# 16x64 attention on pairs of heads in row and column groups, with a matmul mask and inverses widened by GpSimd

**Profiler page.** The page is one execution under the profiler, slowest core; times in us unless marked ns, Lnnn a source line. Parts: engine busy times, 40 slices in busy tenths (PEclk is TensorE's granted clock), DMA queues, the critical chain, the costliest instruction groups (busy, mean ns, idle before and its releaser), DMA issues. The chain is left out here.

```text
span 3046.9 us, 41989 instructions
## 1 busy us (share of the span) xinstructions
PE 2401.9 (79%) x14291; PEld 1660.6 (55%) x14291; DVE 1916.2 (63%) x4688; ACT 1106.3 (36%) x2322; POOL 610.5 (20%) x880
## 2 busy tenths in 40 slices
PE   4677888799987977247999968468899998798992
PEld 2323444477763545135888855357788888244441
DVE  6579999444435536784767675637777777655523
ACT  3224445355543543214444424101222222155550
POOL 1123221000013200222323220114223321222100
PEclk9759999899996989668999988769999999599995
DMA  0043331200004200000000010110000000422210
GB/s 26 16 126 90 97 109 59 66 1 1 1 7 104 65 13 22 0 0 29 1 1 1 1 27 1 25 29 1 1 1 1 1 1 7 107 69 52 63 12 17
DMA packets 108911, 95.39 MB, mean 31 GB/s; under 512 B 61110, under 2 KB 96222, under 8 KB 105374
## 3 DMA queue, kind: packets, MB, share of 16 engines
q1 hardware_dynamic: 75422, 91.67, 11.5%
q10 hardware_dynamic: 33280, 1.05, 0.5%
HBM read 76.89 MB, written 14.81 MB: 30 GB/s over the span
## 5 line engine op out<-in xcount | busy, mean ns | idle before, releaser
L886 DVE TENSOR_REDUCE L_xattn_mx<-L_xattn_psS 128x1 f32<-128x512 f32 x512 | 326.2, 683 | 147.8 <-PE L_xattn_psS L1011 143.5
L569 ACT ACTIVATE L_attn_pr<-L_attn_psS,L_attn_negm 128x256 f32<-128x256 f32 (+1 forms) x512 | 201.3, 444 | 550.9 <-DVE L_attn_negm L398 550.8
L1126 ACT ACTIVATE L_xattn_PT<-L_xattn_psT 128x512 f32<-128x512 f32 x512 | 284.4, 598 | 171.6 <-PE L_xattn_psT L1023 164.3
L1037 PE MATMUL L_xattn_psO<-L_xattn_PT,L_xattn_V 128*32 128x256 f32 x2048 | 264.4, 404 | 41.9 <-DVE L_xattn_PT L897 41.9
L519 PE MATMUL L_attn_psO<-L_attn_V,L_attn_prT 128*128 128x65 f32 x1792 | 241.5, 277 | 45.1 <-DVE L_attn_prT L404 45.0
L496 PE MATMUL L_attn_psS<-L_attn_k,L_attn_q 128*128 128x256 f32 x1024 | 274.8, 392 | 2.6 <-ACT L_attn_pr L569 2.1
L1011 PE MATMUL L_xattn_psS<-L_xattn_KR,L_xattn_QR 72*128 72x512 bf16 x512 | 222.6, 439 | 53.8 <-DVE L_xattn_mx L886 29.6
L519 PEld LDWEIGHTS L_attn_psO<-L_attn_V,L_attn_prT 128*128 128x128 f32 x1792 | 229.7, 199 | 50.2 <-DVE L_attn_prT L404 48.7
L397 DVE TENSOR_REDUCE L_attn_mx<-L_attn_psS 128x2 f32<-128x512 f32 x256 | 176.6, 690 | 112.8 <-PE L_attn_psS L496 111.5
L496 PEld LDWEIGHTS L_attn_psS<-L_attn_k,L_attn_q 128*128 128x128 f32 x1024 | 193.6, 196 | 51.7 <-issue 26.2
L1841 DVE TENSOR_TENSOR L_ffn_wt<-L_ffn_act,L_ffn_cw 128x512 f32<-128x512 f32 x128 | 88.4, 692 | 185.3 <-ACT L_ffn_act L1958 172.8
(11 more groups left out here) (540 smaller groups left out, 4514.9 us busy)
## 6 DMA issues: line engine op xcount, KB each, us to landing
L_xattn_KR<-L_xattn_k_parts SPq DMA_DIRECT2D x96, 192.0 KB
L_xattn_floor_w<-L_xattn_staged_floor SPq DMA_DIRECT2D x8, 2048.0 KB, 8.1
L_xattn_QR<-L_xattn_q_parts SPq DMA_DIRECT2D x32, 288.0 KB
L_xattn_k_parts<-L_xattn_ks SPq DMA_DIRECT2D x48, 128.0 KB, 2.7
L_xattn_ctxT<-in_ctx SPq DMA_DIRECT2D x24, 192.0 KB, 2.4
L_attn_QR<-L_attn_q_parts SPq DMA_DIRECT2D x16, 288.0 KB
L_attn_KR<-L_attn_k_parts SPq DMA_DIRECT2D x48, 96.0 KB
L_xattn_q_parts<-L_xattn_qs SPq DMA_DIRECT2D x48, 64.0 KB, 2.5
```

The source lines that it names most:

```text
L569: ins = nc.scalar.activation(pr[n % 3][:, t, 0:width], psS[n % 2][:, t, 0:width], ACT.Exp, bias=negm[:, n % 4, t:t + 1], scale=SCALE)
L886: nc.vector.reduce_max(mx[:, b % 2, u, hd:hd + 1], psS[n % 2][:], AX.X).then_inc(s_used, 1)
L1037: ins = nc.tensor.matmul(psO[r:r + HW, g % 2], V[b % NV][:, kt, n % H], PT[(n * NU + kt // 2) % NPT][:, kt % 2], start=(kt == 0), stop=(kt ...
L1126: nc.scalar.activation(PT[i % NPT][:], psT[i % NPS][:], ACT.Exp).then_inc(exp_ready, 1)
```

**Starting point.**

- median of 3 runs: 3055.58 us (3050.69 to 3059.39)
- profiled execution, its own time: 3048.61 us, span 3046.9 us
- granted TensorE clock, mean of the span: 0.871
- busy over the span: PE 79%, VectorE 63%, ScalarE 36%, GpSimd 20%
- `L2_attn`, 1600 to 1700 us: PE 95%, VectorE 70%, ScalarE 46%, GpSimd 29%, clock 0.98
- `L2_attn`, 1500 to 1700 us: 66 heads
- `L3_attn`, 2300 to 2400 us: PE 95%, VectorE 78%, ScalarE 24%, GpSimd 30%, clock 0.97
- `L3_attn`, 2100 to 2500 us: 97 heads
- copy of turned probabilities (L404), one: 546 ns causal, 679 ns in `L3_attn`
- exponential of 128 columns (L569), one: 368 ns

**Reference program.**

```python
# L2_attn (causal); x is [8, 256, 128], layer-normalised
q = (x @ Wq).reshape(B, N, H, Dh).transpose(0, 2, 1, 3)
kv = x @ Wkv
k, v = ...                                   # halves of kv, as q
s = jnp.einsum('bhid,bhjd->bhij', q * scale, k)
gm = jax.lax.stop_gradient(jnp.max(s, axis=-1, keepdims=True))
p = jnp.where(causal_mask, 0.0, jnp.exp(s - gm))     # triu(1): later keys
num = jnp.einsum('bhij,bhjd->bhid', p, v)
out = num / (jnp.sum(p, axis=-1, keepdims=True) + 1e-08)
return out.transpose(0, 2, 1, 3).reshape(B, N, H * Dh) @ Wo + bo

# L3_attn
h = layernorm(x) * ln_scale + ln_bias
c_q, c_kv = h @ w_down_q.T, h @ w_down_kv.T          # 64 wide each
q, k, v = ...                                # up-projected from c_q, c_kv to 16 heads of 64
q, k = rope(q), rope(k)
attn = jax.nn.softmax(jnp.einsum('bhqd,bhkd->bhqk', q, k) * scale, axis=-1)
out = jnp.einsum('bhqk,bhkd->bhqd', attn, v)
out = out.transpose(0, 2, 1, 3).reshape(b, s, H * DH) @ w_out.T + residual
```

**Modification.** Only `layer_attention_heads64` is rewritten. A step is now a pair of heads, 64 steps a layer. Scores take 64 partitions of the array for each head of the pair, and the values write each head's output to its own 64 partitions of PSUM, with 256 queries as the moving side; this gives the output already turned. In `L2_attn` the mask is a bf16 matmul that adds -1e30 into the scores' bank after the maximum. The sums come from the exponential's accumulator; VectorE inverts them, GpSimd widens each inverse to 64 columns, PE turns that into PSUM, ScalarE copies the raw output to SBUF, and VectorE multiplies the two. The scores have three PSUM banks, the turned probabilities two, output and widened inverse share one. In `L3_attn` ScalarE instead of VectorE copies the turned probabilities, and the 64-row projections run as row pairs. The norm moves from VectorE to GpSimd, with `bn_aggr`, and the residual goes into x on GpSimd.

```diff
-            def maximum(n):
...
-            def normalise(n):
...
+            def widen(n):                                    # GpSimd
+                pool.wait_ge(inverted, n + 1)
+                wait(pool, r_ready, n - 2)
+                nc.gpsimd.tensor_copy(rinv[n % 3][:], inv[:, n % 4, :, :, None].to_broadcast((P, TB, 2, DH))).then_inc(rinv_ready, 1)
...
+            def maxima(n):                                   # VectorE
+                wait(dve, exp_ready, 2 * (n - 3))
+                for r in range(2):
+                    g = 2 * n + r
+                    dve.wait_ge(s_ready, g + 1)
+                    link.mark(nc.vector.reduce_max(mx[:, n % 4, :, r], psS[g % 3][:], AX.X))
+                link.wait()
+                nc.vector.tensor_scalar(negm[:, n % 4], mx[:, n % 4], -SCALE, None, ALU.mult).then_inc(negm_ready, 1)
+
+            def copy_turned(n):                              # VectorE if causal, else ScalarE
+                wait(dve, pv_done, n - 1)
+                for r in range(2):
+                    dve.wait_ge(p_turned, 2 * n + r + 1)
+                    nc.vector.tensor_copy(prT[n % 2][:, r, 0:WB], psT[r][:, 0:WB]).then_inc(prT_ready, 1)
+
+            def invert(n):
+                dve.wait_ge(exp_ready, 2 * n + 2)
...
+                nc.vector.reciprocal(inv[:, n % 4], ssum[:, n % 4]).then_inc(inverted, 1)
+
+            def combine(n):
...
+                dve.wait_ge(raw_ready, n + 1)
+                dve.wait_ge(r_ready, n + 1)
...
+                nc.vector.tensor_tensor(aoT[b % 2][:, j], raw[n % 2][:], psOR[:, 1], ALU.mult).then_inc(ao_ready, 1)
...
+            for n in range(FIRST, LAST):                     # order of VectorE
+                if 0 <= n - 3 < NN:
+                    combine(n - 3)
+                if causal and 0 <= n - 2 < NN:
+                    copy_turned(n - 2)
+                if 0 <= n < NN:
+                    maxima(n)
+                for group in slots[n]:
+                    for job in group:
+                        read(job)
+                if 0 <= n - 1 < NN:
+                    invert(n - 1)
...
+            def scores(n):                                   # PE
...
+                wait(pe, exp_ready, 2 * n - 1)
+                for t in range(TB):
+                    for r in range(2):
+                        g = 2 * n + r
+                        at = slice(r * DH, (r + 1) * DH)
+                        ins = nc.tensor.matmul(psS[g % 3][:, t], qk[b % 2][at, j, 0, t * P:(t + 1) * P], qk[b % 2][at, j, 1], start=(t == 0 or not causal), stop=True, skip_group_check=causal)
+                        if t == TB - 1:
+                            ins.then_inc(s_ready, 1)
+
+            def block_later(n):
...
+                pe.wait_ge(negm_ready, n + 1)
+                for r in range(2):
+                    for t in range(TB):
+                        ins = nc.tensor.matmul(psS[(2 * n + r) % 3][:, t, t * P:(t + 1) * P], m.identb[:], maskb[:], start=False, stop=True, skip_group_check=True)
+                    ins.then_inc(mask_done, 1)
...
+            def weigh(n):
...
+                wait(pe, ao_ready, n)
+                for k in range(2):
+                    first = k * P if causal else 0
+                    width = S - first
+                    for r in range(2):
+                        hd = 2 * j + r
+                        pe.wait_ge(prT_ready, 2 * n + r + 1)
+                        ins = nc.tensor.matmul(psOR[r * DH:(r + 1) * DH, 0, first:S], V[b % 2][:, k, hd * DH:(hd + 1) * DH], prT[n % 2][:, r, k * S:k * S + width], start=(k == 0), stop=(k == 1))
                 ins.then_inc(pv_done, 1)
 
+            def spread_inverse(n):
+                pe.wait_ge(rinv_ready, n + 1)
+                for t in range(TB):
+                    ins = nc.tensor.transpose(psOR[:, 1, t * P:(t + 1) * P], rinv[n % 3][:, t].rearrange("p r e -> p (r e)"), m.ident[:])
+                ins.then_inc(r_ready, 1)
+
+            for n in range(FIRST, LAST):                     # order of PE
+                if 0 <= n < NN:
+                    scores(n)
+                for group in slots[n]:
+                    run(group)
+                if 0 <= n - 2 < NN:
+                    weigh(n - 2)
+                    spread_inverse(n - 2)
+                if causal and 0 <= n < NN:
+                    block_later(n)
+                if 0 <= n - 1 < NN:
+                    turn_probs(n - 1)
...
             def exps(n):                                     # ScalarE
+                wait(act, p_turned, 2 * (n - 2))
+                wait(act, inverted, n - 3)
                 act.wait_ge(negm_ready, n + 1)
...
+                for r in range(2):
+                    if causal:
+                        act.wait_ge(mask_done, 2 * n + r + 1)
+                    for t in range(TB):
+                        width = (t + 1) * P if causal else S
+                        ins = nc.scalar.activation(pr[n % 3][:, r, t, 0:width], psS[(2 * n + r) % 3][:, t, 0:width], ACT.Exp, bias=negm[:, n % 4, t, r:r + 1], scale=SCALE,
+                                                   accum_out=ssum[:, n % 4, t, r:r + 1])
+                    ins.then_inc(exp_ready, 1)
...
+            def copy_out(n):
+                act.wait_ge(r_ready, n + 1)
+                wait(act, ao_ready, n - 1)
+                nc.scalar.copy(raw[n % 2][:], psOR[:, 0]).then_inc(raw_ready, 1)
+
+            for n in range(FIRST, LAST):                     # order of ScalarE
+                if not causal and 0 <= n - 2 < NN:
+                    copy_turned(n - 2)
+                for group in slots[n]:
+                    for job in group:
+                        read(job)
+                if 0 <= n < NN:
+                    exps(n)
+                if 0 <= n - 2 < NN:
+                    copy_out(n - 2)
```

More of the change, by code:

```diff
@@ new lines, in layer_attention_heads64 @@
+    slots = {n: [] for n in range(FIRST, LAST)}
+    for b in range(B):
+        base = NP * b
+        slots[max(base - 4, FIRST)].append([("T", b, 0)])
+        if not causal:
+            slots[max(base - 3, FIRST)].append([("C", b, 0)])
+        for j in range(NP):
+            slots[max(base - 2 + j, FIRST)].append(pair_jobs(b, j))
+        for half in range(2):
+            for i, group in enumerate(value_jobs(b, half)):
+                slots[base - 1 + 3 * half + i].append(group)
+        for t in range(TB):
+            slots[base + NP + 3 + 2 * t].append([("O", b, t)])
@@ L190, in layer_attention_heads64 @@
+    place = {job: n for n, job in enumerate(job for n in range(FIRST, LAST) for group in slots[n] for job in group)}
     with ExitStack() as es:
         sb, ps, sem = allocators(nc, es, pre)
-        KW = D if causal else LAT
         wq, wk, wv = sb("wq", [P, H * DH]), sb("wk", [P, H * DH]), sb("wv", [P, H * DH])
[L194 to L198, removed]
-            rotc, rots = ([sb(f"{v}{i}", [P, 2, S]) for i in range(2)] for v in ("rotc", "rots"))
@@ L200, in layer_attention_heads64 @@
[L200 to L209, removed]
@@ new lines, in layer_attention_heads64 @@
+        stats, moments_s = sb("stats", [P, TB, 6]), [sb(f"moments{i}", [P, TB, 2]) for i in range(2)]
+        eps, veps, rstd = sb("eps", [P, TB]), sb("veps", [P, TB]), sb("rstd", [P, TB])
+        h, hT = [sb(f"hn{i}", [P, TB, D]) for i in range(2)], [sb(f"hT{i}", [P, S]) for i in range(2)]
+        qk = [sb(f"qk{i}", [P, NP, 2, S]) for i in range(2)]
+        V = [sb(f"V{i}", [P, TB, H * DH]) for i in range(2)]
+        mx, negm, ssum, inv = (sb(v, [P, 4, TB, 2]) for v in ("mx", "negm", "ssum", "inv"))
@@ new lines, in layer_attention_heads64 @@
+        rinv = [sb(f"rinv{i}", [P, TB, 2, DH]) for i in range(3)]
+        pr = [sb(f"pr{i}", [P, 2, TB, S]) for i in range(3)]
+        prT = [sb(f"prT{i}", [P, 2, 2 * S]) for i in range(2)]
+        raw, aoT = [sb(f"raw{i}", [P, S]) for i in range(2)], [sb(f"aoT{i}", [P, NP, S]) for i in range(2)]
+        psS = [ps(f"psS{i}", [P, TB, S]) for i in range(3)]
+        psT = [ps(f"psT{i}", [P, 2 * S]) for i in range(2)]
+        psOR = ps("psOR", [P, 2, S])
+        psA = [ps(f"psA{i}", [P, 2, S]) for i in range(2)]
@@ L242, in layer_attention_heads64 @@
[L242 to L252, removed]
@@ L271, in layer_attention_heads64 @@
         else:
[L272 to L276, removed]
+            loads = [(wd[:, 0, i], d[f"{pre}_w_down_q"]) for i in range(2)] + [(wd[:, 1, i], d[f"{pre}_w_down_kv"]) for i in range(2)]
@@ L285, in _ @@
             link = Links(pool, pool_chain)
[L287 to L312, removed]
@@ L328, in _ @@
+            norm(1)
             if not causal:
[L329 to L337, removed]
+                inner_norm(1)
+            for n in range(FIRST, LAST):
+                for group in slots[n]:
+                    kind, b, j = group[0]
+                    if kind == "P" and not causal:
+                        rotate(b, j // 2)
+                if 0 <= n - 1 < NN:
```

(173 more changed lines are left out.)

284 lines of the change are left out of this document (99 added, 185 removed).

**Predicted.** The prediction took PE, 95% busy, to bound both layers before, and a loop between VectorE and ScalarE after. Its terms, 38 - 10 - 141 - 20 = -133 us, gave 2920 us, range 2850 to 2995.

**After the run.** The kernel now needs 4.5% less time.

The kernel after takes 2917.94 us (median of four runs, 2914.34 to 2922.89) against 3055.54 us before: 137.6 us less, ratio 0.9552 with a 95% interval of 0.9532 to 0.9571. The forecast was 2920 us. The two layers share the gain unevenly. Each is measured here from GpSimd's first instruction in it to the end of its last addition into x; the start is the part of it before the first scores.

A forecast was written before the change was run, and what follows sets the result against it.

The forecast's parts named there:

- That row groups overlap as column groups do: On PE in both layers: assumed without a row; scores fall from 1.8 us a pair to about 1.0.
- The start: Start of each layer: projections no longer stand ahead of the first head; some 10 us won in L2_attn, about 20 in L3_attn.
- The loop of VectorE and ScalarE in `L2_attn`: Expected limit of L2_attn once PE is relieved: about 6.7 us a pair, slightly more than before, 38 us lost.
- four exponentials and four accumulator reads: ScalarE terms of the L2_attn loop: exponentials 1.7 us by 0.467 and 0.368, reads 0.8 us at 193 ns.
- The terms for which it named no row: In the L2_attn loop: mask 0.4 us, output copy 0.4, product 0.4, negation and handovers 0.5.
- That the same loop limits `L3_attn`: L3_attn, mask and copies out of the loop: about 5.4 us a pair, 6.0 with stalls, 141 us won.
- the starting figure: L3_attn before the change: about 8.2 us a pair of heads on PE, from 97 heads in 400 us.

**Why the prediction was right in its sum, and where its parts were off.**

The main cause of the measured outcome: two matmuls on different halves of the array run at once, and PE was the limit of both layers, 95 and 93% busy in their steady stretches. With all scores, values and 64-row projections made over the whole array instead, at the same number of instructions and with the rest of the change kept, the kernel took 3061.5 us, as long as before (ratio 1.0024, 1.0012 to 1.0036). Against the 2917.9 us of the kernel after, the overlap is worth 143.6 us, and the rest of the change, taken together and without the overlap, about nothing: it loses 27 us in `L2_attn` and wins 22 in `L3_attn`. What the rest is worth beside the overlap was not measured.

- **That row groups overlap as column groups do.** The prediction had only column groups in the trace, at 0.13 us an instruction, and assumed the rest. Right: 1024 score instructions over 64 rows fill 147.4 us of PE, 0.144 us each; over 128 rows, 248.4 us. The forecast of 1.0 us a pair for scores, projections and values came out at 0.97, 0.96 and 1.01 in `L3_attn`. The Trainium skill, page "TensorE: Matmul & The Clock Gate", section "Why this matters for your kernels", states that matmuls which land in distinct row groups run concurrently, at most 4 ns apart in their starts. The records here agree on the overlap, but not on the distance, with 35 to 43 ns between two row groups and 6 to 14 between two column groups.
- **The start.** Forecast 10 and 20 us won by not making all projections ahead of the first head; measured 11.4 and 16.0. Right in size; no run separates the projections from the norm, which moved to GpSimd in the same stretch.
- **The loop of VectorE and ScalarE in `L2_attn`, forecast at 6.7 us a pair and therefore 38 us lost.** Mis-sized, and the limit in a part of the steps only: its plain step takes 5.24 us, the mean is 5.8, and the layer won 20.6 us in all. The loop sets three of eight steps: there the mask on PE waits for VectorE (13 of 35 pairs). In the other five PE's own order comes last, its scores, jobs and values with the first head's exponentials; the prediction took PE as no limit any more. Without the accumulator the layer took 18.4 us less, four reads less in the steps of the first kind and two in most of the others. With the scores alone over all rows, steps of the first kind grew by 0.05 us and those of 5.51 by 0.64. The size failed chiefly in one term: four exponentials and four accumulator reads were taken as 2.5 us, the sum of their lengths, and take 1.60 from the first start to the next instruction's. An exponential of 256 columns is 0.47 us long, but what follows starts 0.36 after it; a read is 0.20 long and costs 0.09. The prediction read PE by its starts and ScalarE by its lengths. The terms for which it named no row (mask, output copy, product, negation and handovers: 1.7 us) came to 1.39.
- **That the same loop limits `L3_attn`, forecast at 6.0 us a pair with stalls, so 141 us won besides the start.** This step failed: the loop, forecast at 5.4 us before stalls, is not the limit, and what comes on top of the plain step was not 0.6 but 2.2 us a pair. Without the accumulator the layer took 435.9 instead of 436.2 us, so the loop does not limit it. In steps without long jobs PE works without a gap and needs 4.18 us; in the others it has the jobs to do and stands before them, and the mean is 6.35: of the 2.2 us, 0.9 are PE's standing (7.4 us a batch) and the rest its jobs and the stretch at the lower clock. Without the start the layer won 101 us (510.5 to 409.3). Of the 40 us that are missing, some 14 lie in the starting figure: a pair before took 7.98 us over the whole layer (510.5 / 64), not the 8.2 read from its middle. The other 25 are the 6.40 us reached (409.3 / 64) instead of 6.0. All of PE's standing is waiting for job banks that VectorE still reads, 35.0 us in 250 us of the layer, 18.7 of them before the value projections, which want both banks: with values projected for two of eight batches only, the layer took 49.8 us less, 8 us a batch, half of it PE's standing, and the granted clock, which had fallen to 0.56 for 3.9 us after a wait of 2.07 us, stayed at 1.00 in the batch read. What the waits before the other jobs cost (16.3 of the 35.0 us) was not tried.

The two misses have opposite signs, `L2_attn` 49 us better than forecast and `L3_attn` 44 us worse, which is why the sum, -138 against -133, came out so near. The mechanism behind the gain was forecast; that the total came out within 3 us was luck.

**What to carry to other kernels.**

Where PE is the limit and operands fill half of its rows or columns, place two such matmuls on different halves; count what a pair costs from start to start, and test it with a control that spans the whole array, not with another order. Size a loop across engines by the start of each instruction to the start of the next, on every engine, as lengths overlap. After such a relief, look at the steps that carry extra jobs: here a job that needs both banks of its pool stood in PE's order for 2.07 us until VectorE had read them.

**What the runs showed of the hardware that was not expected.**

Matmuls of two groups ran beside each other although the program has all of one head's before the other's: the time did not move (2920.36 against 2917.94 us), and in the values the second head's first instruction starts 13 ns after the first head's, with three of the first head's behind it in time but ahead of it in the program. The Trainium skill, page "TensorE: Matmul & The Clock Gate", section "The mechanism", states that matmuls start and end in program order. In these records, across groups, they do not stand in the order in which the kernel writes them. Whether the engine or the step that builds the program puts them so, no run here shows.

An accumulator read on ScalarE, 193 to 203 ns long by its row, cost 0.09 us: four exponentials take 1.60 us to the next instruction's start with their reads and 1.23 without, and the next exponential starts before the read ends.

TensorE's clock fell within a stretch that is 86% busy: after a wait of 2.07 us the granted clock was 0.56 for the next 3.9 us, that is mostly 1.2 GHz, and eight value matmuls took 1.87 instead of 1.08 us. The length of the wait alone does not tell it: of 14 waits of 2.07 or 2.08 us before value projections in this layer, nine were followed by the lower clock and five were not. Where PE had more to do and the same wait was 1.46 to 1.48 us long, in the run with the scores over all rows, none of 15 was.
